# Loading and casting the first weight pieces another way, in a fused layer of selective scan and experts

### What does this kernel compute?

```python
xn = layernorm(x)                                   # x: 16 x 2048 x 1024, f32
# selective scan
u, v  = split(xn @ in_proj_w.T + in_proj_b)         # 1024 each
delta = softplus(u @ delta_proj_w.T)
B     = u @ b_proj_w.T + b_proj_b                   # 8 groups x 16 states
uc    = silu(causal_conv4(u))
h     = exp(delta * A) * h + (delta * uc) * B       # along time, 1024 x 16 states
attn  = (h @ c_param) * silu(v)
# experts
shared = swiglu(xn @ w_shared_in) @ w_shared_out
hid    = swiglu(xn @ w1_shared)                     # one hidden layer for all 8 experts
routed = sum over the top 2 of 8 experts: p_e * (hid @ w2[e])
out    = x + attn + shared + routed
```

### What does the change do?

- The first four x tiles are asked for ahead of the other inputs, tiles 2 and 3 into buffers of `rep` that are still free.
- Of the 32 weight pieces, the first 26 are loaded as f32 by SyncE into four staging buffers (those of `hrow`, `ost` and the last quarter of `w1`), cast by ScalarE into the ring, and stored from there to `wsb`. The other 6 keep their casting transfers, issued later.
- The copies of x to the output for chunks 4 to 7, four of 2 MB, become 16 of 512 KB at other slots; the casts of `w2` are spread over 15 slots each instead of 8; those of `w1` move.
- The product `du` of chunks 6 and 7 goes from GpSimd to VectorE.
- For chunk 0 the routing products `gt` and `rk` come later.

```diff
+N_HW = 26
+DU_DVE = 6
...
-                w.append((b + 17 + 1.5 * i if c else -65.5 + 0.5 * i, "gt", (c, i)))
+                w.append((b + 17 + 1.5 * i if c else -12 + 0.5 * i, "gt", (c, i)))
...
-            w.append((b + 38 if c else -52, "rk", (c,)))
+            w.append((b + 38 if c else 10, "rk", (c,)))
...
-        (on_act if g % 2 else on_dve)(-128 + g // 4, ("wu", g))
+        (on_act if g % 2 else on_dve)(-108 + g // 4, ("wu", g))
...
-            s = on_pool(a + 2, ("du",) + args)
+            s = (on_dve if c >= DU_DVE else on_pool)(a + 2, ("du",) + args)
...
-        on_pool(-24 + 3 * n, ("wc", n))
-        on_pool(140 + 8 * n, ("w2c", n))
+        on_pool(140 + 15 * n, ("w2c", n))
+    for n in range(32 - N_HW):
+        on_pool(14 + 9 * n, ("wc", n))
     for n in range(4):
-        on_pool(50 + 8 * n, ("w1c", n))
-    for c in range(CADD, NCH):
-        sp.append((80 * c - 120, ("xcp", c)))
+        on_pool((20, 36, 52, 76)[n], ("w1c", n))
+    for n in range(4 * CADD, 4 * NCH):
+        sp.append((tile_slot(n) + 7, ("xcp", n)))
...
-        if n < 40:
-            s = max(s, done[first] - 11)
-        sp.append((s, ("pc", n)))
+        if n < N_HW:
+            s = on_act(math.floor(max(s, done[first] - 7)), ("wc", n))
+            sp.append((s + 1, ("wb", n)))
+            sp.append((a_at[("wc", n - 4)] + 1 if n >= 4 else -107, ("ws", n)))
+        else:
+            if n < 40:
+                s = max(s, done[first] - 11)
+            sp.append((s, ("pc", n)))
...
                 s.dma_start(kper[:], kper_h).then_inc(S.s_kp, 16)
+                s.dma_start(xtok_of(2), x_h[256:384, :]).then_inc(S.sx2, 16)
+                s.dma_start(xtok_of(3), x_h[384:512, :]).then_inc(S.sx3, 16)
...
+                    elif kind == "ws":
+                        n = key[1]
+                        if n < 4:
+                            s.wait_ge(S.dv_wu, 4)
+                            s.wait_ge(S.ac_wu, 4)
+                        else:
+                            s.wait_ge(S.ac_wc, n - 3)
+                        s.dma_start(stage[n % 4], wst_h[WC_ORDER[n]]).then_inc(wss[n % 4], 16)
+                    elif kind == "wb":
+                        n = key[1]
+                        s.wait_ge(S.ac_wc, n + 1)
+                        s.dma_start(wsb_h[WC_ORDER[n]], ring[:, n % R_PC, :]).then_inc(wbs[n % R_PC], 16)
...
+                        if kind == "wc":
+                            sc.wait_ge(wss[c % 4], 16 * (c // 4 + 1))
+                            if c >= R_PC:
+                                nm, val = piece_done(c - R_PC)
+                                sc.wait_ge(SEM[nm], val)
+                                sc.wait_ge(wbs[c % R_PC], 16 * (c // R_PC))
+                            sc.activation(ring[:, c % R_PC, :], stage[c % 4], AF.Copy).then_inc(S.ac_wc, 1)
...
+                        elif kind == "du":
+                            n = 8 * c + key[2]
+                            v.wait_ge(S.dv_cv, n + 1)
+                            v.wait_ge(S.ac_dl, n + 1)
+                            v.tensor_tensor(du[:, n % 2, :], du[:, n % 2, :], dlt[:, key[2], :], ALU.mult
+                                            ).then_inc(S.dv_du, 1)
...
                 def take_pieces(key):
                     for n in PIECE_OF[key]:
-                        t.wait_ge(pcs[n % R_PC], 16 * (n // R_PC + 1))
+                        if n < N_HW:
+                            t.wait_ge(S.ac_wc, n + 1)
+                        else:
+                            t.wait_ge(pcs[n % R_PC], 16 * PC_COUNT[n])
```

More of the change, by code:

```diff
@@ L113, in build_plan @@
     done = {}
-    a_at, v_at, p_at = {}, {}, {}
+    a_at, v_at, p_at, du_at = {}, {}, {}, {}
     free_at = []
@@ L223, in build_plan @@
             free = on_dve(a + 1, ("cv",) + args)
-            s = on_pool(a + 2, ("du",) + args)
+            s = (on_dve if c >= DU_DVE else on_pool)(a + 2, ("du",) + args)
+            du_at[args] = s
             sp.append((s + 1, ("ust",) + args))
@@ L319, in build_plan @@
         s = done[pieces[n - R_PC][2]] + 1 if n >= R_PC else -100
-        if n < 40:
-            s = max(s, done[first] - 11)
-        sp.append((s, ("pc", n)))
+        if n < N_HW:
[6 more added lines that the diff above has]
+            sp.append((s, ("pc", n)))
     for r in range(32 * NCH):
         c, cb = divmod(r, 32)
-        s = p_at[("du", c, cb // 4)] + 4
+        s = du_at[(c, cb // 4)] + 4
         if r >= R_REP:
@@ L364 @@
             PIECE_OF.setdefault(_first[:3] + (_i,), []).append(_n)
+PC_COUNT = {}
+for _n in range(N_HW, len(PIECES)):
+    PC_COUNT[_n] = 1 + sum(_m % R_PC == _n % R_PC for _m in range(N_HW, _n))
 WC_ORDER = list(dict.fromkeys(_p[0] for _p in PIECES))
+assert WC_ORDER[:N_HW] == [_p[0] for _p in PIECES[:N_HW]]
 PE_N = {key: n for n, (_, key) in enumerate(PE_L)}
@@ L596, in build @@
     sem_names = """
-    sx0 sx1 s_ks s_kp s_kt s_wu0 s_wu1 s_wd0 s_wd1 s_wbp s_wgt s_w10 s_w11 s_w12 s_w13 s_wc0 s_wc1 s_wc2 s_wc3 s_wc4 s_wc5 s_wc6 s_wc7 s_xs xr0 xr1 s_w2c s_xcp s_pad s_lst
+    sx0 sx1 s_ks s_kp s_kt s_wu0 s_wu1 s_wd0 s_wd1 s_wbp s_wgt s_w10 s_w11 s_w12 s_w13 s_wc ws0 ws1 ws2 ws3 wb0 wb1 wb2 wb3 wb4 sx2 sx3 s_xs xr0 xr1 s_w2c s_xcp s_pad s_lst
     pc0 pc1 pc2 pc3 pc4 rp0 rp1 rp2 rp3 rp4 rp5 rp6 rp7 br0 br1 s_bst os0 os1 ob0 ob1 s_xa s_dst0 s_dst1 us0 us1
@@ L601, in build @@
     pe_y pe_xt pe_u pe_bp pe_gt pe_rk pe_dl pe_cv pe_v pe_si pe_hd pe_ou pe_lt pe_xe pe_em
-    ac_set ac_wu ac_xn ac_xt ac_u ac_bp ac_ge ac_de ac_dl ac_ct ac_vt ac_st ac_ht ac_stt ac_ou ac_xe ac_em
-    dv_set dv_wu dv_bn dv_gl dv_g dv_cv po_du dv_v dv_z dv_s dv_m dv_hs dv_hm dv_et dv_tk
+    ac_set ac_wc ac_wu ac_xn ac_xt ac_u ac_bp ac_ge ac_de ac_dl ac_ct ac_vt ac_st ac_ht ac_stt ac_ou ac_xe ac_em
+    dv_set dv_wu dv_bn dv_gl dv_g dv_du dv_cv po_du dv_v dv_z dv_s dv_m dv_hs dv_hm dv_et dv_tk
     po_set po_lx po_ln po_halo
@@ L697, in build, with du_done, xtok_of, x_here @@
         gts, wls, sxs = [S.gt0, S.gt1], [S.wl0, S.wl1], [S.sx0, S.sx1]
-        wcs = [S.s_wc0, S.s_wc1, S.s_wc2, S.s_wc3, S.s_wc4, S.s_wc5, S.s_wc6, S.s_wc7]
+        wss = [S.ws0, S.ws1, S.ws2, S.ws3]
+        wbs = [S.wb0, S.wb1, S.wb2, S.wb3, S.wb4]
+        w1f = w1[:, 3].rearrange("p k m -> p (k m)").bitcast(F32)
+        stage = [hrow[:].rearrange("p a f -> p (a f)"), ost[:].rearrange("p a f -> p (a f)"),
+                 w1f[:, 0:1024], w1f[:, 1024:2048]]
+        repf = rep[:, 0:4].rearrange("p r a f -> p (r a f)").bitcast(F32)
         xrs = [S.xr0, S.xr1]
         dsts, w1s = [S.s_dst0, S.s_dst1], [S.s_w10, S.s_w11, S.s_w12, S.s_w13]
+        def du_done(n):
+            return (S.dv_du, n + 1 - 8 * DU_DVE) if n >= 8 * DU_DVE else (S.po_du, n + 1)
         def tile_of(n):
             return xnT[:, n // 4 % 2, n % 4] if n < 4 * DIR else xf[:]
+        def xtok_of(n):
+            return repf[:, 1024 * (n - 2):1024 * (n - 1)] if n in (2, 3) else xtok[:, n % 2, :]
+        def x_here(n):
+            if n in (2, 3):
+                return (S.sx2, S.sx3)[n - 2], 16
+            return sxs[n % 2], 16 * max(n // 2, 1)
         def off(ap):
@@ L723, in _ @@
                         n = 4 * key[1] + key[2]
-                        if n < 2:
+                        if n < 4:
                             continue
@@ L729, in _ @@
                     elif kind == "xcp":
-                        c = key[1]
-                        s.dma_start(out_h[TC * c:TC * (c + 1), :], x_h[TC * c:TC * (c + 1), :]
+                        n = key[1]
+                        s.dma_start(out_h[128 * n:128 * (n + 1), :], x_h[128 * n:128 * (n + 1), :]
                                     ).then_inc(S.s_xcp, 16)
+                    elif kind == "ws":
+                        n = key[1]
+                        if n < 4:
+                            s.wait_ge(S.dv_wu, 4)
[4 more added lines that the diff above has]
+                    elif kind == "wb":
+                        n = key[1]
+                        s.wait_ge(S.ac_wc, n + 1)
+                        s.dma_start(wsb_h[WC_ORDER[n]], ring[:, n % R_PC, :]).then_inc(wbs[n % R_PC], 16)
                     elif kind == "pc":
@@ L735, in _ @@
                         src = PIECES[n][0]
[L736 to L740, removed]
+                        nm, val = piece_done(n - R_PC)
+                        s.wait_ge(SEM[nm], val)
+                        if n - R_PC < N_HW:
+                            s.wait_ge(wbs[n % R_PC], 16 * ((n - R_PC) // R_PC + 1))
+                        if n < 64:
+                            k = WC_ORDER.index(src)
+                            if k < N_HW:
+                                s.wait_ge(wbs[k % R_PC], 16 * (k // R_PC + 1))
+                            else:
+                                s.wait_ge(S.s_wc, 16 * (32 - N_HW))
                         s.dma_start(ring[:, n % R_PC, :], wsb_h[src]).then_inc(pcs[n % R_PC], 16)
@@ L782, in _ @@
                         n = 8 * c + g
```

(33 more changed lines are left out.)

### What did one profiled run look like?

The page is one execution under the profiler, slowest core; times in us unless marked ns, Lnnn a source line. Parts: engine busy times, 40 slices in busy tenths (PEclk is TensorE's granted clock), DMA queues, the critical chain, the costliest instruction groups (busy, mean ns, idle before and its releaser), DMA issues.

```text
span 2429.6 us, 36581 instructions; the slowest of 8 cores (2374.1 to 2429.6 us)
## 1 busy us (share of the span) xinstructions
PE 1679.8 (69%) x8410; PEld 717.9 (30%) x8410; DVE 1592.3 (66%) x1815; ACT 1224.9 (50%) x2048; POOL 1717.7 (71%) x1581
## 2 busy tenths in 40 slices
PE   1615458766766857877877977877788778646575
PEld 0202113322322322333332423332333233213232
DVE  2039439886697747997978998967686768570000
ACT  2335336644554436654754764666566646453232
POOL 2248628755686646866875987889888989795686
PEclk9857779888888877898988987998898889878797
DMA  7579964698769978689466554675786568645787
GB/s 174 37 131 193 100 126 126 191 177 113 155 140 190 177 112 193 186 190 133 144 161 178 116 155 124 217 152 142 169 242 149 140 145 228 152 92 87 161 124 132
DMA packets 183504, 367.67 MB, mean 151 GB/s; under 512 B 28814, under 2 KB 62734, under 8 KB 180960
## 3 DMA queue, kind: packets, MB, share of 16 engines
q1 hardware_dynamic: 121888, 241.91, 37.4%
q0 software_dynamic: 61408, 123.42, 33.9%
HBM read 442.51 MB, written 127.48 MB: 235 GB/s over the span
## 4 chain that ended last, share of the span: by engine, by line
DMA 28%; issue 21%; POOL 16%; DVE 14%; PE 12%; ACT 4%; SPq 2%; another core or an unknown queue 1%; DVEq 1%; POOLq 0%; ACTq 0%
POOL dbu L1305 11%; DVE h L1017 9%; DMA out<-xtok,xf 8%; DMA ring<-wsb 7%; PE pG L1459 4%; DMA dud<-du 4%; DMA out<-ost 3%; DMA rep<-dud 2%; PE pG L1588 2%; PE pG L1549 2%; DMA w1s<-w2b,xf 2%; ACT pA L858 2%; DMA xtok<-x 2%; SPq L817 1%
## 5 line engine op out<-in xcount | busy, mean ns | idle before, releaser
L1305 POOL TENSOR_TENSOR dbu<-rep,brep 128x512 bf16<-128x512 bf16 x1024 | 1192.6, 1249 | 293.1 <-DVE h L1017 262.2
L1017 DVE TENSOR_TENSOR_SCAN h<-pA,state,dbu 128x512 bf16<-128x512 f32 x768 | 946.5, 1267 | 275.2 <-POOL dbu L1305 235.6
L858 ACT ACTIVATE pA<-rep,acol 128x512 f32<-128x512 bf16 x1024 | 702.8, 689 | 716.8 <-DVE h L1017 696.0
L1459 PE MATMUL pG<-xnT,ring 128*128 128x512 bf16 x1536 | 410.7, 419 | 161.0 <-DMA ring<-wsb 147.0
L1588 PE MATMUL pG<-w1s,xn 128*128 128x512 bf16 x1136 | 300.5, 419 | 121.8 <-DMA w1s<-w2b,xf 70.0
L1017 DVE TENSOR_TENSOR_SCAN h<-pA,dbu 128x512 bf16<-128x512 f32 x256 | 301.4, 1206 | 12.9 <-ACT pA L858 6.7
L1459 PEld LDWEIGHTS pG<-xnT,ring 128*128 128x128 bf16 x1536 | 152.6, 105 | 377.2 <-issue 251.1
L1452 PE MATMUL pY<-h,csel 128*32 128x512 bf16 x1024 | 109.4, 417 | 196.4 <-DVE h L1017 195.6
L869 ACT ACTIVATE tt<-pG 128x512 f32<-128x512 f32 x256 | 148.3, 582 | 108.7 <-PE pG L1459 58.6
L1588 PEld LDWEIGHTS pG<-w1s,xn 128*128 128x128 bf16 x1136 | 113.5, 105 | 281.7 <-issue 189.4
L1559 PE MATMUL pG<-ring,smid 128*128 128x512 bf16 x512 | 138.5, 419 | 55.1 <-DVE s_t L1267 16.6
(11 more groups left out here) (134 smaller groups left out, 1807.4 us busy)
## 6 DMA issues: line engine op xcount, KB each, us to landing
rep<-dud SPq DMA_DIRECT2D x256, 256.0 KB, 7.3
ring<-wsb SPq DMA_DIRECT2D x256, 256.0 KB, 6.7
brep<-bd SPq DMA_DIRECT2D x64, 512.0 KB, 7.7
xtok<-x SPq DMA_DIRECT2D x32, 512.0 KB, 6.8
w2b<-w POOLq DMA_DIRECT2D x32, 512.0 KB, 13.3
dud<-dlt SPq DMA_DIRECT2D x16, 512.0 KB, 4.3
wsb<-wst POOLq DMA_DIRECT2D x32, 256.0 KB, 9.8
dud<-du SPq DMA_DIRECT2D x64, 128.0 KB, 3.2
```

Source lines behind the costliest of these rows:

```text
L858: sc.activation(pA[:, k % R_DA, :], rep[:, rr % R_REP, 0, :], AF.Exp, scale=acol[:, col:col + 1]).then_inc(S.s_exp, 1)
L1017: v.tensor_tensor_scan(h[:, k % R_H, :], pA[:, k % R_DA, :], dbu[:, k % R_DB, :], 0.0 if c % 4 == 0 else state[:, si:si + 1], ALU.mult, AL ...
L1305: g.tensor_tensor(dbu[:, k % R_DB, :], rep[:, rr % R_REP, 1, :], brep[:, n % 2, ng, :], ALU.mult).then_inc(S.s_dbu, 1)
L1459: ins = t.matmul(bank, lhs[:, 128 * kc:128 * (kc + 1)], xnT[:, c % 2, :, kc, :], start=(kc == 0), stop=(kc == 7))
```

### What were the times without the change?

| | |
|---|---|
| median of 3 runs (range) | 2457.73 us (2449.6 to 2507.49) |
| profiled execution: its time, span of its slowest core | 2431.19 us, 2429.6 us |
| busy: TensorE, VectorE, ScalarE, GpSimd | 69%, 66%, 50%, 71% |
| chain that ended last: transfers, issue, GpSimd, VectorE, TensorE | 28%, 21%, 16%, 14%, 12% |
| software queue, hardware queue: MB | 123.42, 241.91 |
| scan's step on VectorE, product on GpSimd, exponential on ScalarE: mean | 1267, 1249, 689 ns |

### Faster or slower?

The edit saved 3.2% of the run time.

The change made the kernel faster: 2365.8 us (median of 4 runs) against 2453.7 in the same comparison; the ratio is 0.968, 95% interval 0.957 to 0.979. Forecast were 2,310 us and some 150 us saved.

What follows compares the result with a forecast made beforehand. Transfers coming late to a scan of 1,024 ordered steps, not an engine, were taken as the bound. Savings of 10 + 25 + 40 + 70 + 5 = 150 us off 2,458 gave a forecast of 2,310 us, range 2,230 to 2,395.

Steps and rivals of the forecast that it cites:

- The sign: Whole kernel: faster by over 2% at chance 0.89, within 2% at 0.08, slower at 0.03.
- the start: Before the scan: x tiles loaded first save 10 us, fewer casting transfers ahead of the first delta-product store save 25.
- the first chunk: Scan's first chunk: casts on ScalarE remove the 45.66 us chain on one ring piece; 40 us saved.
- the copies: x to output: four 2 MB copies cause stalls of some 30 us each; in 512 KB parts, 70 us saved.
- the tail after the scan keeps its length: After the scan's last step: no change in length, so nothing saved there.
- Loading the x tiles first: Start: removes the wait for x tiles queued behind 4 MB of input weights; about 10 us back.
- The wait of 34.35 us for the first store of the delta product: Start: casting transfers of the 32 pieces fill the queues; with 26 gone, 25 us saved.
- the casts on ScalarE take this chain away: First chunk: casting on ScalarE removes the 45.66 us spent on one ring piece; 40 us counted.
- The products on VectorE: Late products moved to VectorE: perhaps 5 us saved.
- The way to the other side: ScalarE waits at casts, exponentials behind: 26 waits of 3 us cost 78; without copies' gain near 2,465 us; slower 0.03.
- the other terms: Forecast savings besides the copies': 10 and 25 us at the start, 40 in the first chunk, 5 for products on VectorE.

Runs made afterwards that it cites:

- the later parts alone: Kernel before with the 16 copies of 512 KB in new slots, w2 casts over 15 slots each and products of chunks 6 and 7 on VectorE: ratio 0.9926.

### Why was the prediction right, and where its sum was not?

**The sign and the range were right; the saving was put at 150 us and measured at 88** (medians; 79 us by the ratio of 0.968). The main cause of the gain is the opening: with the x tiles loaded first, the input weights cast after the statistics, and 26 weight pieces staged (loaded as f32 and cast by ScalarE) instead of cast by transfers, the scan starts 68 us earlier (mean of the cores, 162.1 to 94.0 us) and is 44 us ahead at step 128 of 1,024; at the end of the span the lead is 54.5 us on the mean, so four fifths are there by step 128. With the copies and w2 casts put back to their old places, 0.967 and 0.974 of the time of before were measured in two executions; the new copies, w2 casts and products on VectorE alone gave 0.9926 (0.987 to 0.998). Within the opening, each part alone gave about half: the new order at the start 0.986 (0.978 to 0.995), the staged pieces without it 0.977 and 0.987 in two executions.

That the sum fell into its range is in part luck. The lead before the first step, 68 us, is about twice what was forecast for the start; the first chunk and the copies, 110 us of the sum, gave a loss of 24 us and a gain of 7 to 18. That the tail after the scan keeps its length was right: 244.7 us before, 244.9 after.

**The start, put at 35 us, was too small and half wrong in cause.** Loading the x tiles first was put at 10 us; TensorE's first projection came 23.5 us earlier on the core followed (57.8 to 34.3 us), but only because the casts of the input weights also moved behind the x statistics: with x first and these casts in place it came at 59.7 us. The wait of 34.35 us for the first store of the delta product was laid to the casting transfers. More of it came from eight scatters, small transfers by which each chunk writes its routed tokens, 8 bytes to a row, to a list in DRAM; the change's move of the routing products sends those of chunk 0 out later, and the prediction left this out. With x first and the scatters moved, but all casting transfers in place, the wait was 12.59 us; with most casting transfers gone but the scatters put back, the scan started 30 us later (123.5 us against 94.0).

**The first chunk, put at 40 us saved, lost 24** (its 128 steps took 268 us before and 292 after). The step that failed is "the casts on ScalarE take this chain away": the wait changed its name. TensorE waited 59.7 us in all for ring pieces before (the chain's 45.66 us were one of their loads); ScalarE waits 85.4 us in all for staged f32 pieces after, on the core followed. Its cause is in the main not weight traffic. With w1's first three quarters cut to an eighth of their bytes these waits were still 87.8 us; without the 16 scatters of chunks 0 and 1 they fell to 21.6, the transfers between 143 and 182 us moved 245 GB/s instead of 93, and step 128 came at 325 us instead of 386. The time of the first 128 steps (means) puts it in order: 228 us with no scatters inside; 256 with one set of eight and staged pieces, 268 and 275 with one set and casting transfers (the kernel before and the later parts alone, whose other set goes out ahead of the scan); 292 to 306 with two sets and staged pieces (286 with w1 cut), 322 and 325 with two sets and casting transfers. So two sets cost 64 us in the kernel after, some 30 each, and beside casting transfers the second set alone some 50; staging saves 12 to 33, less than the 40 forecast. The scatters that left the start fell into this chunk, and their move nets nothing that can be seen: with the routing put back the ratio was 0.970 (0.949 to 0.992).

**The copies, put at 70 us, gave at most 7 to 18.** From step 128 to step 639 the lead grew by 7 us on the mean; the later parts alone gave 0.7% (18 us), products on VectorE included. The failing step is to have laid stalls of 24.73 and 43.06 us to the 2 MB copies because these were issued near them: eight scatters went out at the same time as each of the two. The only one of the four copies that went out with neither scatters nor a large add beside it is followed by a piece of 18.13 us. After the change, stalls of 25 to 31 us are still there with copies of 512 KB, and most of the long ones, before and after, stand behind a set of eight scatters or a transfer that adds 2 MB to the output, neither of which the change touches. For these later chunks that is read from the traces, not tried. The swing in between, 69 steps ahead at 1000 us and 37 at 1400 on the core followed, comes from the new places of copies and w2 casts: with both put back, 414 steps were done by 1000 us instead of 463, and 635 by 1400 instead of 648. Which of the two does it was not separated. Part of the loss may be that the last copies leave so late that GpSimd's first add waits 19.2 us for them, though a set of scatters ends just ahead of this wait too.

**The products on VectorE, put at 5 us**, were not run alone; between step 639 and the last the lead grew by 3.5 us.

**The way to the other side**, ScalarE in order at casts with the exponentials behind it, is real: those 85.4 us are such waits, and from 90 to 360 us the scan on VectorE waited 50.7 us, in four waits, for exponentials. That 85.4 comes near the 78 us named is chance: these are five waits for loads slowed by scatters, not 26 of 3 us. Its time of 2,465 us does not follow either: 2,458 less the 80 us of the other terms and plus 78 is 2,456. It did not turn the sign, since the scan had started 68 us earlier.

### What carries over to other kernels?

When busy transfer engines move little, look at what was issued just before the stretch, small scattered writes above all, and not at the largest transfer beside it; leaving the suspect out shows it in one run. A stall that changes place and releaser but keeps its length has not been removed: compare the time at which fixed steps of the work are done, not the waits. A gain at a start that feeds an ordered stage counts only as far as it is still there some hundred steps on.

### What did the runs show of the hardware?

Eight indirect scatters of 128 rows of 8 bytes, 8 KB in all, cost the scan some 30 us per set (without two sets the first 128 steps took 228 us instead of 292), by slowing the other transfers: with them the core's 16 engines moved 93 GB/s from 143 to 182 us, without them 245, while the share of their time that packets took was 98% and 93%. The Trainium skill, in "DMA: Bandwidth & Descriptors", Specifications, says that transfers below 512 B fall short of line rate because the engine reads, modifies and writes. No run here shows that mechanism, nor why larger transfers beside them slow down; the rates are all that was measured.

While this lasted, SyncE's own issuing stood still: in the kernel after, three single transfers, of kinds issued in 0.3 to 0.7 us ahead of the scatters and after them, took 13.55 to 14.66 us each to issue between 153 and 196 us, so whatever stood behind them in that order went out late too.
